# A factorization-machine tower on one core: order of groups, of sums, of low-part matmuls, and products made in pairs

### Which function is being tuned?

```python
e = stack([tbl_f[ids[:, f]] for f in range(39)], axis=1)       # (2048, 39, 16)
x0 = xk = e
for idx, (W, b) in enumerate(((w0, b0), (w1, b1), (w2, b2))):   # W: (39, fields of xk, 128)
    z = relu(einsum('bhd,bkd,hks->bsd', x0, xk, W) + b[None, :, None])
    if idx != 2:
        xk = z[:, :64, :]
        direct.append(z[:, 64:, :])
    else:
        direct.append(z)
logit = sum(concatenate(direct, axis=1), axis=-1)               # (2048, 256)
h = concatenate([logit, dense_ctx], axis=1)
h = maximum(h @ W_top1 + b_top1, 0)
h = maximum(h @ W_top2 + b_top2, 0)
y = h @ W_top3
```

### What was edited?

The kinds of layer 1's groups are put in another order, with as many of each kind; it now ends with two whole groups. The chunk that holds a field alone, whose low-weight matmul is left out, moves from the last place (chunk 19) to chunk 3, and the pieces of the broadcast input follow. VectorE takes `sum_2`, `logits` and `sum_10` after layer 0 of the next tile and ahead of its wait for layer 2's input; before, `sum_2` and `logits` stood ahead of layer 0 and `sum_10` behind layer 2. TensorE issues the low-part matmuls of a split group after the next group's high-part or whole matmuls, and after the last group of a layer at once. In layers 1 and 2, an even group and the next are multiplied by one VectorE instruction of four chunks where neither is of kind V.

```diff
--- before.py
+++ after.py
@@ -46,13 +46,14 @@
 PIECE = 4
 PIECES = CHUNKS // PIECE
 ALONE = 2 * (PIECES - 1) * PIECE + PIECE - 1
+TWIN = PIECE - 1
 TURNED_FIRST = P // D_TILE
 TURN_LAST = (FIELDS - TURNED_FIRST) * D_TILE
 TURNS = 2
 AHEAD = (FIELDS + 1) // 2
 
 WHOLE, ON_VECTOR, ON_POOL = "N", "V", "G"
-KINDS = {0: "GVNN", 1: "NGVNGNGVNG", 2: "NGVGNGVGNG"}
+KINDS = {0: "GVNN", 1: "NGVGNGVGNN", 2: "NGVGNGVGNG"}
 BEFORE_START = 10
 LO_PASSES = 5
 LO_LATER = 2
@@ -61,6 +62,11 @@
 HID1, HID2 = 512, 256
 GATHERS = (AHEAD, TURNED_FIRST - AHEAD, FIELDS - TURNED_FIRST)
 STORES = 16 * 3
+
+
+def first_field(k):
+
+    return 2 * PIECE * ((k - 1) % PIECES)
 
 
 def rows(layer, c):
@@ -101,7 +107,7 @@
 
 START, START_GROUPS, START_SPLITS, START_PARTS = stretch([0])
 BLOCK, BLOCK_GROUPS, BLOCK_SPLITS, BLOCK_PARTS = stretch([1, 0, 2] * TILES)
-assert WHOLE not in (KINDS[1][-1], KINDS[2][-1])
+assert WHOLE not in (KINDS[1][TWIN // GROUP], KINDS[2][TWIN // GROUP])
 assert BLOCK_GROUPS % SLOTS == 0 and BLOCK_SPLITS % PARTS == 0
 LAST, _, _, _ = stretch([1, 0, 2] * (TILES - 1) + [1, 2])
 
@@ -365,13 +371,13 @@
 
             def load_bcast(i, q, k):
 
-                first = 2 * k * PIECE
+                first = first_field(k)
                 n = min(PIECE, FIELDS - first - PIECE)
                 pairs = x0_bcast[:, k * PIECE:k * PIECE + n, :].rearrange("p c n -> p (c n)")
                 sp.dma_start(pairs, source(i, first, q, [[0, HALF], [PIECE * COLS, 2], [1, n * COLS]]))\
                     .then_inc(bcast_loaded[k], 16)
                 if n < PIECE:
-                    sp.dma_start(x0_bcast[:, CHUNKS - 1, :], source(i, ALONE, q, [[0, P], [1, COLS]]))\
+                    sp.dma_start(x0_bcast[:, TWIN, :], source(i, ALONE, q, [[0, P], [1, COLS]]))\
                         .then_inc(bcast_loaded[k], 16)
 
             store_x0t(0)
@@ -501,11 +507,11 @@
                 by_field = t[name].rearrange("(f p) s -> p f s", p=HALF)
                 for k in range(PIECES):
                     for j in range(2):
-                        first = (2 * k + j) * PIECE
+                        first = first_field(k) + j * PIECE
                         n = min(PIECE, FIELDS - first)
                         act.dma_start(w[j:P:2, k * PIECE:k * PIECE + n, :], by_field[:, first:first + n, :])\
                             .then_inc(cin_w_loaded, 16)
-                act.dma_start(w[1:P:2, CHUNKS - 1, :], by_field[:, ALONE, :]).then_inc(cin_w_loaded, 16)
+                act.dma_start(w[1:P:2, TWIN, :], by_field[:, ALONE, :]).then_inc(cin_w_loaded, 16)
             for l in range(3):
                 act.dma_start(bias[l][:], t[f"b{l}"].rearrange("(p a) -> p a", a=1)).then_inc(bias_loaded, 16)
 
@@ -537,7 +543,7 @@
 
             act.wait_ge(w_made, 1)
             for layer in (1, 2):
-                at = place[layer, CHUNKS - 1]
+                at = place[layer, TWIN]
                 act.dma_start(w_hi[1:P:2, at, :].bitcast(fp32), w_lo[1:P:2, at, :].bitcast(fp32))\
                     .then_inc(w_twin_loaded, 16)
 
@@ -702,7 +708,7 @@
                                                            w_hi[0:r, at:at + n, :].bitcast(fp32), ALU.subtract)
             last.then_inc(w_made, 1)
 
-            def multiply(i, group):
+            def wait_for_slot(i, group):
 
                 at, before = slot_before(i, group)
                 if group.kind == ON_VECTOR:
@@ -713,6 +719,20 @@
                         dve.wait_ge(product_used, number(at, before) + 1)
                     else:
                         dve.wait_ge(lo_ready[before.kind], part_number(at, before) + 1)
+
+            def multiply_pair(i, group, other):
+
+                wait_for_slot(i, group)
+                wait_for_slot(i, other)
+                at, c, n = slot(i, group), group.c, 2 * GROUP
+                assert slot(i, other) == at + 1 and other.c == c + GROUP and at + 1 < SLOTS
+                nc.vector.tensor_tensor(products[:, at:at + 2, :, :].rearrange("p s c n -> p (s c) n"),
+                                        xk[group.layer][:, :].unsqueeze(1).broadcast_to([P, n, COLS]),
+                                        x0_bcast[:, c:c + n, :], ALU.mult).then_inc(product_ready, 2)
+
+            def multiply(i, group):
+
+                wait_for_slot(i, group)
                 for c, n in group_parts(group):
                     r = rows(group.layer, c)
                     if group.layer == 0:
@@ -732,15 +752,22 @@
 
             def make(i, layer, tile=None):
 
-                due = []
+                due, paired = [], None
                 for group in layer:
+                    if group is paired:
+                        continue
                     if group.layer == 1 and group.c % PIECE == 0:
                         k = group.c // PIECE
-                        dve.wait_ge(bcast_loaded[k], 16 * (2 if k == PIECES - 1 else 1) * (tile + 1))
+                        dve.wait_ge(bcast_loaded[k], 16 * (2 if k == 0 else 1) * (tile + 1))
                     if due and group.kind == ON_VECTOR:
                         low_part(i, due.pop(0))
-                    multiply(i, group)
-                    if due and due[0].g + LO_LATER <= group.g:
+                    other, done = layer[group.g + 1] if group.layer > 0 and group.g % 2 == 0 else None, group.g
+                    if other is not None and ON_VECTOR not in (group.kind, other.kind):
+                        multiply_pair(i, group, other)
+                        paired, done = other, other.g
+                    else:
+                        multiply(i, group)
+                    if due and due[0].g + LO_LATER <= done:
                         low_part(i, due.pop(0))
                     if group.kind == ON_VECTOR:
                         due.append(group)
@@ -780,20 +807,19 @@
                     first_layer, next_zeroth, second_layer = layers(i, q, last)
                     dve.wait_ge(xk_ready[1], tile + 1)
                     make(i, first_layer, tile)
+                    if next_zeroth:
+                        dve.wait_ge(pair_loaded, 16 * 2 * BANDS * (tile + 2))
+                        dve.wait_ge(stack_ready, tile + 2)
+                        make(i, next_zeroth)
                     if q > 0:
                         sum_2(i, q - 1)
                     elif not first:
                         sum_2(i - 1, TILES - 1)
                         logits(i - 1)
-                    if next_zeroth:
-                        dve.wait_ge(pair_loaded, 16 * 2 * BANDS * (tile + 2))
-                        dve.wait_ge(stack_ready, tile + 2)
-                        make(i, next_zeroth)
+                        dve.wait_ge(logits_ready, i)
+                    sum_10(i, q)
                     dve.wait_ge(xk_ready[2], tile + 1)
                     make(i, second_layer)
-                    if q == 0 and not first:
-                        dve.wait_ge(logits_ready, i)
-                    sum_10(i, q)
 
             work(0, first=True)
             with dve.Fori(1, BLOCKS - 1) as i:
@@ -827,6 +853,16 @@
                 nc.tensor.matmul(xk[layer][:, :], twice[:, :], xk_once[:, :], start=True, stop=True)\
                     .then_inc(xk_ready[layer], 1)
 
+            def low_passes(i, group, z_now, ends, used):
+
+                pe.wait_ge(lo_ready[group.kind], part_number(i, group) + 1)
+                for c in range(group.c, group.c + group.n):
+                    r, at = rows(group.layer, c), place[group.layer, c]
+                    last = nc.tensor.matmul(z_now, w_hi[0:r, at, :],
+                                            product_lo[0:r, part_slot(i, group), c - group.c, :],
+                                            start=False, stop=(ends and c == group.c + group.n - 1))
+                last.then_inc(product_used, used)
+
             def contract(i, layer, tile, q, feed_after=None, feed_layer=None, feed_tile=None):
 
                 which = layer[0].layer
@@ -838,6 +874,7 @@
                     pe.wait_ge(z_evac[1], tile + 1)
                 elif not (isinstance(tile, int) and tile < 2):
                     pe.wait_ge(z_evac[2], tile - 1)
+                late = None
                 for group in layer:
                     chunks = range(group.c, group.c + group.n)
                     ends = group is layer[-1]
@@ -847,22 +884,25 @@
                             r = rows(which, c)
                             last = nc.tensor.matmul(z_now, w_whole[0:r, place[which, c], :],
                                                     product_of(i, group, c, 1)[:, 0, :],
-                                                    start=(c == 0), stop=(ends and c == chunks[-1]))
+                                                    start=(c == 0), stop=(ends and late is None and c == chunks[-1]))
+                        if late is None:
+                            last.then_inc(product_used, 1)
+                        else:
+                            low_passes(i, late, z_now, ends, 2)
```

(15 more changed lines are left out.)

### What did one profiled run look like?

How to read it: one execution, slowest core, us unless ns; L and a number is a source line. 1 busy time by engine, 2 the same in 40 slices (tenths; PEclk the granted TensorE clock), 3 DMA queues, 4 the chain that set the end, 5 groups by cost and what they waited for, 6 DMA issues and landing times. The chain is left out here.

```text
span 2624.9 us, 32478 instructions
## 1 busy us (share of the span) xinstructions
PE 2480.5 (94%) x8896; PEld 1601.6 (61%) x8896; DVE 2247.9 (86%) x2042; ACT 1292.4 (49%) x1504; POOL 2133.0 (81%) x1303
## 2 busy tenths in 40 slices
PE   0599999999999999999999999999999999999998
PEld 0366666656666666666656666666666656666665
DVE  1498889898898988889898888989889888889986
ACT  1255545545545545545545545545545545445543
POOL 6698788888888888888888888888888888886654
PEclk9999999999999999999999999999999999999999
DMA  4757557567566657557567566657656566656641
GB/s 88 181 184 221 159 177 218 144 191 222 146 194 203 160 187 220 171 164 218 146 194 217 157 189 207 167 171 218 186 157 209 153 191 213 170 180 205 182 146 76
DMA packets 122575, 471.44 MB, mean 180 GB/s; under 512 B 26091, under 2 KB 58030, under 8 KB 82291
## 3 DMA queue, kind: packets, MB, share of 16 engines
q1 hardware_dynamic: 93520, 461.35, 58.1%
q0 software_dynamic: 19968, 5.15, 2.0%
q10 hardware_dynamic: 9059, 4.60, 0.7%
HBM read 463.34 MB, written 7.61 MB: 179 GB/s over the span
## 5 line engine op out<-in xcount | busy, mean ns | idle before, releaser
L436 POOL TENSOR_TENSOR product_lo<-products,product_hi 128x1024 fp32r<-128x1024 f32 (+1 forms) x640 | 1524.2, 2398 | 326.0 <-ACT product_hi L568 321.2
L722 DVE TENSOR_TENSOR products<-xk,x_bcast 128x1024 f32<-128x1024 f32 x1024 | 1208.5, 1213 | 275.0 <-PE xk L827 217.0
L568 ACT CAST product_hi<-products 128x1024 fp32r<-128x1024 f32 (+1 forms) x640 | 669.3, 1048 | 994.3 <-DVE products L722 922.4
L848 PE MATMUL z_bank<-products,w_whole 128*128 128x512 f32 (+2 forms) x2176 | 1015.7, 594 | 3.7 <-DVE products L722 3.3
L856 PE MATMUL z_bank<-product_hi,w_hi 128*128 128x512 f32 (+1 forms) x1920 | 986.1, 514 | 26.1 <-ACT product_hi L568 25.8
L428 POOL DMA_INDIRECT gathered_x<-in_tbl,ids_now x624 | 602.9, 966 | 141.3 <-issue 125.5
L858 PE MATMUL z_bank<-product_hi,w_lo 128*128 128x512 f32 (+1 forms) x1792 | 705.3, 394 | 0.0
L862 PE MATMUL z_bank<-product_lo,w_hi 128*128 128x512 f32 (+1 forms) x1920 | 606.0, 397 | 42.6 <-POOL product_lo L436 42.3
L848 PEld LDWEIGHTS z_bank<-products,w_whole 128*128 128x128 f32 (+2 forms) x2176 | 407.5, 189 | 337.8 <-issue 283.1
L856 PEld LDWEIGHTS z_bank<-product_hi,w_hi 128*128 128x128 f32 (+1 forms) x1920 | 362.2, 189 | 235.6 <-issue 143.0
L858 PEld LDWEIGHTS z_bank<-product_hi,w_lo 128*128 128x128 f32 (+1 forms) x1792 | 338.6, 189 | 184.0 <-issue 133.4
(11 more groups left out here) (34 smaller groups left out, 541.9 us busy)
## 6 DMA issues: line engine op xcount, KB each, us to landing
x_bcast<-x0t_scratch SPq DMA_DIRECT2D x256, 1024.0 KB, 11.6
x_pair<-x0t_scratch SPq DMA_DIRECT2D x128, 546.0 KB
x_bcast<-x0t_scratch SPq DMA_DIRECT2D x64, 768.0 KB, 9.6
x_pair<-x0t_scratch SPq DMA_DIRECT2D x64, 468.0 KB
x_bcast<-x0t_scratch SPq DMA_DIRECT2D x64, 256.0 KB, 9.9
x_stack<-x0t_scratch SPq DMA_DIRECT2D x192, 78.0 KB
gathered_x<-in_tbl,ids_now POOLq DMA_INDIRECT x624, 5.3
x0t_scratch<-x0t SPq DMA_DIRECT2D x16, 256.0 KB
```

Source lines behind the costliest of these rows:

```text
L436: nc.gpsimd.tensor_tensor(product_lo[0:r, at, 0:group.n, :], product_of(i, group, group.c, group.n), product_hi[0:r, at, 0:group.n, :].bit ...
L568: nc.scalar.copy(product_hi[0:r, at, 0:group.n, :], product_of(i, group, group.c, group.n))\
L722: last = nc.vector.tensor_tensor(product_of(i, group, c, n), a.unsqueeze(1).broadcast_to([r, n, COLS]), b, ALU.mult)
L848: last = nc.tensor.matmul(z_now, w_whole[0:r, place[which, c], :], product_of(i, group, c, 1)[:, 0, :], start=(c == 0), stop=(ends and c = ...
```

### What were the times without the change?

| what | value |
|---|---|
| median of three runs | 2628.29 us |
| the profiled execution's own time | 2626.74 us |
| its span | 2624.9 us |
| granted TensorE clock, mean | 0.997 |
| TensorE (PE) busy | 2480.5 us, 94% |
| VectorE (DVE) busy | 2247.9 us, 86% |
| GpSimd (POOL) busy | 2133.0 us, 81% |
| ScalarE (ACT) busy | 1292.4 us, 49% |
| TensorE busy between 1000 and 1640 us | 627.68 of 640 us |
| TensorE waits between 60 and 200 us for ScalarE's high part (weights are prepared then) | 22.5 us |

### Faster or slower?

The kernel now needs 2.6% more time.

The changed kernel takes 2696.05 us (2694.04 to 2696.66, four runs) against 2627.99 us before (four runs): a ratio of 1.0257, 95% interval 1.0239 to 1.0275. It is slower by 2.6%, where 2592 us was forecast.

The account below looks back on a forecast made before the run. TensorE, busy 94% of the span, was taken to bound the kernel, leaving only its idle time to win. Sum: 2628 - 36 (GpSimd waits) + 3 (feeding xk) - 3 (other short waits) = 2592 us, range 2574 to 2614 us.

Parts of the forecast that it names:

- that TensorE bounds the kernel: Whole kernel: TensorE is busy 94% of the span, no matmul is added or removed, so only its idle time can be won.
- 36 and 3 us of waits: TensorE's waits: 36 us for GpSimd's low parts should go, and 3 us of other short waits too.
- 3 us for feeding xk: Layer 0: xk fed after four matmuls, not six; an estimated 0.05 us lost in each of 64 tiles, 3 us.
- 36 of the 42.3 us of waiting for GpSimd: TensorE's short waits for GpSimd's low parts, 42.3 us in the body; some 85%, 36 us, expected to go.
- six pairs a tile would save VectorE a little, off the path: Layers 1 and 2: joint products save VectorE about 0.08 us each, an estimate, without being on the path.
- The prediction's case for "slower": Layers 1 and 2: first products 1.13 us later, TensorE waits 0.4 us twice a tile, adding 51 us: 2643 us; slower: 0.07.

### Why was the prediction wrong?

The main cause of the slowdown is not in the work that was changed but in where VectorE's loop over blocks, 267 instructions long, begins in its program. The pairs made the unrolled first block of VectorE shorter by two instructions (190 ahead of the loop and not 192). At each of the 13 returns of the loop VectorE then stood still for 8.2 to 8.6 us while instructions were fetched (80 packets on the queue of instructions and not 15, five more for each return). With two idle instructions more ahead of the loop the same kernel took 2597.33 us and not 2696.05 us; and the kernel before, with two instructions fewer ahead of its loop, took 2725.83 us against 2631.03 us. At each return TensorE waited 4.8 to 5.3 us, and its clock was then granted at 0.50 (1.2 GHz) for 3.4 or 6.8 us; at one of them four matmuls took 3.78 us and not 1.88 us. Over the whole span TensorE waited 67.2 us more for products and was busy 33.8 us longer. All told the 13 returns cost 98.7 us, 7.6 us each.

The Trainium skill ("Runtime: NRT & Kernel Launch", section "Instruction fetch mechanics") says that instructions are held in two blocks of 256, that they are fetched ahead in sequence, and that a taken branch to a block that isn't held stalls for a DMA. The runs agree as to the stall, which left VectorE idle for 7.2 to 8.6 us, and they agree that a loop longer than one block need not fetch: before the change no instruction packet moved between 410 and 2330 us. Worked out from that page, as an estimate, a loop of 267 instructions touches two blocks or three as it lies, which would be why two instructions decide; where the boundaries lie was not measured. Loops that began behind instructions 192, 194 and 206 had no gaps, the loop behind 190 had them.

Why a fetch took as long as 8 us was not tested. From 1040 to 1060 us, as one of the gaps began, the DMA engines were busy to a share of 0.96, mostly with the input loads, and four instruction packets moved between 1050 and 1070 us, at 0.33 us each and two of them 5.1 us apart. So most of the gap is not the moving of instructions; that the fetch stood behind those loads is only argued.

Point by point:

- The step that failed is the first: that TensorE bounds the kernel, with nothing to be lost but what the sum lists. The sum, 2628 less 36 and 3 us of waits plus 3 us for feeding xk, put the fetch of instructions at nothing; it was 98.7 us. The rest of it gave 2592 us; with the loop shifted by two instructions 2597.33 us was measured. That these two are so close is in part luck, as the next points show.
- That 36 of the 42.3 us of waiting for GpSimd would go was right as to the mechanism: 0.4 us of it was left with the loop shifted. But TensorE then waited 14.4 us for VectorE's low parts, for which it had not waited before, so 27.5 us of waiting for low parts went and not 36. Issuing the low matmuls later was worth 26.9 us of the time (2624.21 us without it), moving the sums 19.3 us (2616.63 us without it), each to within about 3 us, by which the kernel before differed between the two sets of measurements (2631.03 and 2628.3 us). About half of the gain is no wait that the profile shows: of the 30.6 us by which the span fell, 14.5 us are TensorE's busy time (2480.5 to 2466.0 us), whose modelled ends can hide short gaps.
- That six pairs a tile would save VectorE a little, off the path, was wrong as to the path. They cost 11.4 us (2585.92 us without them, with the loop shifted as well). VectorE's busy time fell by 11.6 us, but the first product of a pair comes 1.1 us later, and TensorE's waits for VectorE's products are 19.6 us with pairs and 4.0 us without. The prediction's case for "slower" was this later handing over, at 51 us; it was real, but of 11 us, and it is not what made the kernel slower.
- The 3 us for feeding xk earlier did not show as a wait: TensorE's wait there was 1.5 us before and after. Its xk matmuls are shown 3.4 us longer in all (130.9 to 134.3 us), which may be it.
- The new order of layer 1's groups was not tried alone. The three parts tried make 34.8 us (26.9 + 19.3 - 11.4), and 33.7 us were measured for the whole (2597.33 us against 2631.03 us before), so it moved the time by little, or by what it shares with them.

### What carries over to other kernels?

Where an engine's loop is long (here 267 instructions), count the instructions ahead of it when anything there changes, and compare the packets of the instruction queues; a gap of one engine under "issue" once an iteration, with more such packets, was a fetch here, and two harmless instructions ahead of the loop took it away. Time a change at more than one such place before it is judged: here a gain of 1.3% stood as a loss of 2.6%. And weigh what one instruction for two saves (here 11.6 us of VectorE's busy time) against who waits for the first half (here 11.4 us of the kernel's time).

### What did the runs show of the hardware that was not expected?

- Two instructions ahead of the loop, with no work in them, moved the time by 3.6 to 3.8%: 2597 against 2696 us in one kernel, 2631 against 2726 us in the other.
- A return of VectorE's loop that has to fetch costs VectorE 7.2 to 8.6 us; the same return costs nothing that can be seen where the loop begins two or sixteen instructions later. From the branch to the block's first product 11.4 us passed, in the gap of the changed kernel at 1064 us and in that of the kernel before, its loop two instructions earlier, at 1078 us.
- The same "issue" label stood for 13 gaps without any extra instruction packet when the sums were put back at their old places with the loop shifted (34.4 us in all, none at a return), so that the label alone does not show a fetch.
- TensorE's clock fell to 0.50 after 4.82 us in which it had no matmul, and was at 1.00 again in the window from 1075 us, within 9 us of its first matmul. It fell so at all 13 returns, and also in the kernel before with its loop two instructions earlier, where TensorE had waited 3.8 to 4.3 us.
